# Decoder kernel on one core: context comparison taken batch by batch, context values spread among the first row pieces

## What was changed

Layer 0: the second batch's value tiles are computed one behind each key bank (four tiles) and one behind every second of the first eight row pieces (four tiles), in place of all before the row pieces. `mkv` is stored, and the second batch's keys are stacked, behind the DMAs of the first quad's maxima. Layer 1: all four tiles of the first batch are compared and searched before the second batch's queries are taken; each batch has its own gather semaphore, key transposes and split; the first batch's keys are turned (into `out_bank`) after the first comparison of the second batch, and the second batch's within the first row pieces (behind piece 11), split after the first quad's maxima, and stacked between the DMAs of the first two quads' maxima. ScalarE copies comparisons 2 and 3 before the second half of `xT`. TensorE's wait for ScalarE's banks (`act_free`) stands behind the leading row pieces and no longer at piece 4, in all three attentions. The load of the scatter targets in the experts' stage moves by one block.

```diff
-        argmax_ready, gathered = sem("argmax_ready"), sem("gathered")
+        argmax_ready, gathered = sem("argmax_ready"), [sem(f"gathered{b}") for b in range(B)]
+        keys_turned, keys_taken = sem("keys_turned"), sem("keys_taken")
...
-            def keys0(b):
+            def keys0(b, behind=lambda i: None):
                 for c in range(DC):
                     for n in range(S2 // 512):
                         natural(to_dve, 1, ctxT0, B * S2, c, b * S2 + n * 512)
+                        behind(c * (S2 // 512) + n)
...
-            keys0(1)
-            values0(S2 // P, B * S2 // P)
+            keys0(1, lambda i: values0(S2 // P + i, S2 // P + i + 1))
             mark["context_used"] = dr.n
-            mark["values0"] = ar.n
-            def attention(i, keys, ahead, second_half=lambda: None):
+            def late_values(r):
+                t = S2 // P + DC * (S2 // 512) + r // 2
+                if r % 2 and t < B * S2 // P:
+                    values0(t, t + 1)
+                    mark["values0"] = ar.n
+            def attention(i, keys, ahead, behind_row=lambda r: None):
...
-                    if r == 4:
-                        second_half()
-                        pe.wait_ge(act_free, ar.n)
                     row_piece(r)
+                    behind_row(r)
+                pe.wait_ge(act_free, ar.n)
+                if shared:
+                    pe.wait_ge(keys_taken, B)
...
-            attention(0, S2, lambda t: project(0, t))
+            attention(0, S2, lambda t: project(0, t), late_values)
...
-            attention(1, T, transpose_heads, lambda: transpose_by_dim(1))
+            attention(1, T, transpose_heads, lambda r: transpose_by_dim(1) if r == 3 else None)
...
-            compare(0)
-            compare(1)
+            def turn_keys(b):
+                pe.wait_ge(gathered[b], 16 * TJ)
+                wait(pe, keys_taken, b)
+                for j in range(TJ):
+                    t = b * TJ + j
+                    last = pe.transpose(out_bank[0:HD, j * P:(j + 1) * P], gath[:, t * 2 * HD:t * 2 * HD + HD], ident)
+                last.then_inc(keys_turned, 1)
+            for t in range(TJ):
+                compare(t)
             transpose_x(3, TT, TJ)
             queries(0, 1)
-            compare(2)
-            compare(3)
             pe.wait_ge(dve_free, dr.n)
-            for t in range(TJ, TT):
+            compare(TJ)
+            turn_keys(0)
+            for t in range(TJ + 1, TT):
                 compare(t)
-            for b in range(B):
-                pe.wait_ge(gathered, 16 * TT)
-                def emit(bank):
-                    for j in range(TJ):
-                        t = b * TJ + j
-                        last = pe.transpose(bank[0:HD, j * P:(j + 1) * P], gath[:, t * 2 * HD:t * 2 * HD + HD], ident)
-                    return last
-                to_dve(emit)
-            attention(2, T, lambda t: project(2, t))
+            attention(2, T, lambda t: project(2, t), lambda r: turn_keys(1) if r == 11 else None)
...
-            def split(src, p, scale, ready, ring=probs, of_bank=False):
+            def split(src, p, scale, ready, ring=probs, of_bank=False, taken=None):
...
-                if of_bank:
+                if taken is not None:
+                    rest.then_inc(keys_taken, 1)
+                    dve.wait_ge(keys_taken, taken)
+                elif of_bank:
...
-            take_queries(1)
-            own()
-            for t in range(TT):
-                if t in (1, 2):
-                    split_queries(1, t - 1)
+            def compared(t):
                 dve.wait_ge(act_free, mark["compared", t])
                 step(dve.max(top8[:, :], score_rows[t % 2]))
                 sync()
                 dve.max_index(idx8[:, t * 8:(t + 1) * 8], top8[:, :], score_rows[t % 2]).then_inc(argmax_ready, 1)
                 dve.wait_ge(argmax_ready, t + 1)
-            for b in range(B):
-                split(bank()[0:HD, :], [kparts(j, N)[0:HD, b * T:(b + 1) * T] for j in range(3)], 1.0, kparts_ready, of_bank=True)
-            attention(2, T, 4)
+            def split_keys(b, ring):
+                dve.wait_ge(keys_turned, b + 1)
+                split(out_bank[0:HD, :], [kparts(j, N)[0:HD, b * T:(b + 1) * T] for j in range(3)], 1.0, kparts_ready,
+                      ring, taken=b + 1)
+            for t in range(TJ):
+                compared(t)
+            take_queries(1)
+            own()
+            split_queries(1, 0)
+            compared(TJ)
+            split_keys(0, probs)
+            split_queries(1, 1)
+            for t in range(TJ + 1, TT):
+                compared(t)
+            attention(2, T, 4, lambda: split_keys(1, late_rests))
...
+            compared(2)
+            compared(3)
             for t in range(TJ, TT):
                 transposed(xT[:, :], t)
-            for t in range(2, TT):
+            for t in range(TJ, TT):
                 compared(t)
             act.wait_ge(att_sems[1]["values_placed"], QUADS)
-            act.wait_ge(gathered, 16 * TT)
             for b in range(B):
+                act.wait_ge(gathered[b], 16 * TJ)
                 gv = gath[:, :].rearrange("p (t c) -> p t c", t=TT)[:, b * TJ:(b + 1) * TJ, HD:2 * HD]
                 act.copy(v1[:, b * H:(b + 1) * H, :, 0:HD],
                          gv.unsqueeze(1).to_broadcast([P, H, TJ, HD])).then_inc(values_ready, 1)
-            act.wait_ge(kparts_ready, 4 * DC * B + B)
+            act.wait_ge(kparts_ready, 4 * DC * B + 1)
+            act.wait_ge(qparts_ready, 4 * DC * B)
...
-            for b in range(B):
-                for c in range(DC):
-                    third(qparts, slice(c * N + b * T, c * N + (b + 1) * T), qparts_ready)
+            def third_of_queries(b, c):
+                third(qparts, slice(c * N + b * T, c * N + (b + 1) * T), qparts_ready)
+            def third_of_keys(b, ring):
+                third([kparts(j, N) for j in range(3)], slice(b * T, (b + 1) * T), kparts_ready, ring, n=HD)
+            def gather(b):
+                for t in range(b * TJ, (b + 1) * TJ):
+                    pool.wait_ge(argmax_ready, t + 1)
+                    pool.indirect_dma_start(
+                        gath[:, t * 2 * HD:(t + 1) * 2 * HD], None, mkv_scr[b][:, :],
+                        bass.IndirectOffsetOnAxis(ap=idx8[:, t * 8:t * 8 + 1], axis=0)).then_inc(gathered[b], 16)
+            third_of_queries(0, 0)
+            third_of_queries(0, 1)
             pool.wait_ge(mkv_stored, 32)
-            for t in range(TT):
-                pool.wait_ge(argmax_ready, t + 1)
-                pool.indirect_dma_start(
-                    gath[:, t * 2 * HD:(t + 1) * 2 * HD], None, mkv_scr[t // TJ][:, :],
-                    bass.IndirectOffsetOnAxis(ap=idx8[:, t * 8:t * 8 + 1], axis=0)).then_inc(gathered, 16)
-            for b in range(B):
-                third([kparts(j, N) for j in range(3)], slice(b * T, (b + 1) * T), kparts_ready, n=HD)
-            attention(2, T)
+            gather(0)
+            third_of_queries(1, 0)
+            third_of_keys(0, probs)
+            third_of_queries(1, 1)
+            gather(1)
+            attention(2, T, lambda: third_of_keys(1, late_rests))
...
-            sp.wait_ge(dve_free, mark["context_used"])
-            sp.wait_ge(act_free, mark["values0"])
-            for c in range(B):
-                sp.dma_start(mkv_scr[c].rearrange("(s p) c -> p s c", p=P),
-                             mkv[:, c * 256:(c + 1) * 256].rearrange("p (s c) -> p s c", c=2 * HD)
-                             ).then_inc(mkv_stored, 16)
-            sp.wait_ge(mkv_stored, 32)
-            key_rows(1)
-            for c in range(DC):
+            def keys_of_second_batch(c):
+                if c == 0:
+                    sp.wait_ge(dve_free, mark["context_used"])
+                    sp.wait_ge(act_free, mark["values0"])
+                    for b in range(B):
+                        sp.dma_start(mkv_scr[b].rearrange("(s p) c -> p s c", p=P),
+                                     mkv[:, b * 256:(b + 1) * 256].rearrange("p (s c) -> p s c", c=2 * HD)
+                                     ).then_inc(mkv_stored, 16)
+                    sp.wait_ge(mkv_stored, 32)
+                    key_rows(1)
...
-            collect(0, half_free)
+            collect(0, half_free, keys_of_second_batch)
...
-                if j == 1:
+                if j == 2:
...
-            for g in range(HALVES_OF_HEADS):
-                stage_queries(g, 12 + g + 1)
-            for b in range(B):
+            def shared_keys(b):
                 sp.wait_ge(kparts_ready, 16 + b + 1)
                 for s, i in enumerate(K_PARTS):
                     sp.dma_start(kstack[s:EXTRA:SLOTS, b * T:(b + 1) * T],
                                  kparts(i, N)[0:HD, b * T:(b + 1) * T]).then_inc(k_staged[b], 16)
-            collect(2)
+            def second_batch_stacks(half):
```

(7 more changed lines are left out.)

## What the kernel has to compute

```python
# layer 0, cross attention: softmax over the 1024 context rows, with a mask
Q = query @ Wq.T; K = ctx @ Wk.T; V = ctx @ Wv.T        # in 16 heads of 16
out = softmax(where(mask, min, Q @ K.T / 4)) @ V
return out @ Wo.T
...
# layer 1, cross attention: every token picks one context row by its best score
qp = q @ Wq.T
scores = qp @ kv.T                                      # 512 x 1024 for each batch
idx = argmax(scores, axis=-1)
mem = take_along_axis(kv, idx)                          # 512 rows for each batch
mk, mv = split(mem @ Wkv.T)                             # 16 wide, shared by all heads
out = softmax(qh @ mk.T / 4) @ mv
return out @ Wc.T
```

## The kernel as it stood

| | before |
|---|---|
| median of three runs | 1032.23 us |
| the profiled execution | 1031.82 us, span 1030.0 us |
| TensorE (PE) busy | 887.3 us, 86% |
| VectorE (DVE) busy | 694.7 us, 67% |
| ScalarE (ACT) busy | 433.2 us, 42% |
| GpSimd (POOL) busy | 161.6 us, 16% |
| DMA | 77.56 MB, mean 75 GB/s |
| mean granted TensorE clock | 0.909 of full speed |

### One profiled run, no edit

One profiled execution on the slowest core, in us unless ns is written; L12 is line 12 of the kernel. 1 busy time (PEld: TensorE's weight loads), 2 busy tenths in 40 slices (PEclk: granted clock), 3 DMA queues, 4 the chain that ended last, 5 costly groups with the idle time before them and its releaser, 6 DMA issues. The chain is left out here.

```text
span 1030.0 us, 12035 instructions
## 1 busy us (share of the span) xinstructions
PE 887.3 (86%) x4054; PEld 403.7 (39%) x4054; DVE 694.7 (67%) x1142; ACT 433.2 (42%) x833; POOL 161.6 (16%) x194
## 2 busy tenths in 40 slices
PE   6988988899999988998999935999786799976896
PEld 2565653122222225555666611222232122234563
DVE  4667877788888626315661389887377788747965
ACT  0200321388888981222222321777522177752222
POOL 2200122000000000662111141000114000011211
PEclk9986998599999998999999955999898599988998
DMA  8780077300003249212111352212322000110001
GB/s 280 195 270 7 13 162 155 60 2 7 14 14 115 75 160 349 85 24 67 47 42 36 106 123 63 70 26 68 98 71 58 9 10 26 26 38 1 1 0 41
DMA packets 76885, 77.56 MB, mean 75 GB/s; under 512 B 26806, under 2 KB 62216, under 8 KB 76424
## 3 DMA queue, kind: packets, MB, share of 16 engines
q1 hardware_dynamic: 73324, 70.78, 24.5%
q0 software_dynamic: 2640, 5.26, 1.6%
q10 hardware_dynamic: 864, 0.79, 0.3%
HBM read 40.11 MB, written 10.19 MB: 49 GB/s over the span
## 5 line engine op out<-in xcount | busy, mean ns | idle before, releaser
L1044 DVE TENSOR_REDUCE negmax<-row_banks 128x1 f32<-128x1024 f32 (+1 forms) x256 | 300.9, 1215 | 64.3 <-PE row_banks L539 64.2
L539 PE MATMUL row_banks<-arena 100*128 100x512 bf16 (+1 forms) x512 | 210.2, 432 | 49.7 <-DVE negmax L1044 28.8
L551 PE MATMUL act_bank<-arena 99*128 99x512 bf16 x512 | 193.1, 391 | 7.0 <-DMA arena<-max_scr 3.6
L539 PEld LDWEIGHTS row_banks<-arena 100*128 100x128 bf16 (+1 forms) x512 | 48.0, 101 | 220.3 <-DVE negmax L1044 156.6
L325 PE MATMUL row_banks<-arena,parts 128*128 (+1 forms) x324 | 92.3, 425 | 0.5 <-ACT parts L1415 0.5
L1462 ACT ACTIVATE pool<-act_bank 128x512 f32<-128x512 f32 x128 | 70.8, 598 | 51.5 <-PE act_bank L551 51.3
L1462 ACT ACTIVATE pool<-act_bank,maskbias 128x512 f32<-128x512 f32 x128 | 81.3, 688 | 17.1 <-PE act_bank L551 17.0
L1462 ACT ACTIVATE xT<-act_bank,maskbias 128x512 f32<-128x512 f32 x128 | 80.7, 690 | 10.4 <-PE act_bank L551 9.8
L551 PEld LDWEIGHTS act_bank<-arena 99*128 99x128 bf16 x512 | 49.1, 99 | 83.3 <-ACT pool L1462 25.7
L1462 ACT ACTIVATE xT<-act_bank 128x512 f32<-128x512 f32 x128 | 70.2, 606 | 17.6 <-PE act_bank L551 17.5
L562 PE MATMUL out_bank<-xT,arena 128*32 128x512 f32 x512 | 68.2, 605 | 2.2 <-ACT xT L1462 2.2
(11 more groups left out here) (217 smaller groups left out, 1205.2 us busy)
## 6 DMA issues: line engine op xcount, KB each, us to landing
arena<-parts SPq DMA_DIRECT2D x138, 128.0 KB, 2.4
arena<-in_w SPq DMA_DIRECT2D x26, 512.0 KB, 6.4
arena<-parts SPq DMA_DIRECT2D x24, 256.0 KB, 7.6
arena<-wmat SPq DMA_DIRECT2D x28, 128.0 KB
xs_scr<-in_zeros SPq DMA_DIRECT2D x1, 2944.0 KB, 12.7
parts<-xs_scr SPq DMA_DIRECT2D x23, 128.0 KB, 2.0
arena<-in_table SPq DMA_DIRECT2D x4, 512.0 KB, 7.8
arena<-in_ctxT SPq DMA_DIRECT2D x1, 2048.0 KB, 13.3
```

The source lines that it names most:

```text
L539: last = pe.matmul(row_double[double % 2][:, half * 512:(half + 1) * 512], qstack[0:row_rows, u * T + t * P:u * T + (t + 1) * P], kstack[0 ...
L551: pe.matmul(act_bank[n % NS][:, :], kstack[0:KROWS - 1, keys_at(u, k * P, P)], qstack[0:KROWS - 1, u * T:(u + 1) * T], start=True, stop=Tr ...
L1044: dve.tensor_reduce(negmax[:, d * columns:(d + 1) * columns], row_double[n % 2].rearrange("p (c n) -> p c n", c=columns), X_AXIS, ALU.max, ...
```

## Forecast, written ahead of the run

The prediction took each attention's start as a chain of waits (projections or searches, stacking DMA, VectorE's first maxima, TensorE's scores), with TensorE busiest afterwards. It summed 1032.2 - 2 (context values) - 8 (comparison) = 1022.2 us, range 1017.5 to 1027.5.

## Timing with the edit

Change in run time: -1.0%.

The changed kernel takes 1021.8 us (median of four runs, 1019.64 to 1024.49) against 1032.34 us before on the same chip: a ratio of 0.9899, 95% interval 0.9874 to 0.9924, or 10.5 us less. The forecast was 1022.2 us, and the total lies within half a microsecond of it. The terms of its sum lie far from what was measured, as the two traces show when they are laid side by side.

A forecast was written before the change was run, and what follows sets the result against it.

The forecast's parts named there:

- layer 0's context part: Layer 0 context values: first maximum near 162, sixteen maxima of 18.65 us stretched by about 1.5 us; gain about 2 us.
- the comparison in layer 1: Layer 1 comparison: maxima start 8.5 us earlier, less 0.5 us for the second batch's keys; counted as 8 us.
- The first maximum should start near 162: Context values: VectorE's first maximum, at 165.2 before, starts near 162, with four value tiles between key banks, four between row pieces.
- The maxima start there: 8.5 us earlier.: Comparison: last copy and search end near 794.5, first batch's keys already stacked, so maxima start there instead of at 803.0.
- the way to a slower kernel: Comparison: TensorE idles about 5 us, clock falls to 1.2 GHz, some 20 us of work double in part; 1035 us, chance 0.06.
- the forecast chain: Comparison: searches 763 to 773, second queries by 776, four comparisons and key transposes to 791, last search near 794.5, then maxima.
- I charge 0.5 us: Comparison: second batch's gather, transposes and split, about 2 us of VectorE, fall beside the first quad; cost 0.5 us.

## Afterwards

### Why the prediction's total was right and its terms were wrong

The kernel became 10.5 us faster (1021.8 us against 1032.3 us), where 1022.2 us had been forecast as 2 us from layer 0's context part and 8 us from the comparison in layer 1. The cause is not the one that was forecast. The part of the change that reorders the argmax comparison, for which 8 us had been counted, nets nothing that the runs can tell from zero: all of the change without it took 1023.2 us (1021.2 to 1025.2) where the whole change took 1025.6 us (1021.2 to 1026.5) on the same chip (before: 1036.0 us), and the comparison part alone had a ratio of 0.999 (0.9974 to 1.0006). What made the kernel faster is two things of about the same size. One is the context part of layer 0, 6.9 us in the profile, for which 2 us had been counted; about half of it comes from a small store that no longer waits behind twelve bulk transfers. The other is a moved DMA load in the experts' stage, for which nothing had been counted: 3.5 us in the profile, and 6.9 us (4.7 to 9.2) by the times of a kernel with this move alone. An error of 8 us one way and errors of 5 us and 3.5 us the other way cancelled, so that the total's hit is luck.

- **"The first maximum should start near 162", a gain of about 2 us.** This step held as far as it went: VectorE's first row maximum moved from 165.2 to 162.6 us, and the negated maxima of the first quad (four heads) were ready 1.65 us earlier. The term that was left out is the DMA behind it. The maxima go through DRAM before TensorE can compute scores. In the kernel before, their store stood behind 12 stacks of the second batch's keys, with the DMA engines 70% busy, and returned after 4.9 us; with the stacks moved behind it, it returns after 1.5 us. With that move alone the context part got 3.2 us shorter. With the value tiles spread and the stacks left in place it got 3.2 us longer: the stacks then started 3.2 us later and the store returned after 8.9 us. The two halves of the change thus do not add: spreading is worth some 3.7 us (6.9 less 3.2) on top of the move and costs 3 us without it. This is where the forecast of the context part failed: the sum looked at TensorE and VectorE and put the moved DMAs at nothing without a reason. The Trainium skill says under "DMA: Bandwidth & Descriptors", Queues, rings and completion order, that each DMA engine consumes the descriptors of one issuing engine's ring in order; the trace agrees, with SyncE's 24 KB store returning after 8.9, 4.9 or 1.5 us as more or less of the stacks was still ahead of it.

- **The rest of the context part is TensorE's clock.** In both kernels the granted clock fell to 0.50 at about 171 us, while TensorE went at the pace of VectorE's maxima. Before, TensorE stood idle for 2.60 us just ahead of the first scores, and the first 8 us of scores ran at 1.2 GHz; after the change it had row pieces (the products that the maxima are taken of) to compute up to the first scores, and only their first 2 to 3 us ran so. That leaves about 2 us of the stage's 6.9 to the clock. It is not assured: in one further profile of the changed kernel the scores began at the same time but the clock rose 6.4 us later, and the context part gained 4.1 us instead of 6.9.

- **Nothing was counted for the target loads.** The change moves two small loads in the experts' stage by one block. They wait on SyncE for GpSimd's scatters, and the loads of the blocks' rows queue behind that wait, so that TensorE stood still for 3.27 us at 469.3 us. Moved alone, they made the stage 3.5 us shorter and the kernel's ratio 0.9933 (0.9911 to 0.9955), which is 6.9 us. The wait was 3.3 to 4.6 us in the four profiles with the early load, and in the two longest of them the clock fell at its end or 1 us behind; this is the likely reason for the difference, and it is not shown. The diff has this line; no work moves with it, and yet it is a third to a half of what was gained.

- **"The maxima start there: 8.5 us earlier."** The order of events was as foreseen: the first batch's keys were stacked before the last search ended, and the maxima followed it at once. Measured from the start of the stage, they began 4.7 us earlier. Of the missing 3.8 us, 2.8 begin with TensorE's wait of 6.03 us between its third and fourth comparison: the granted clock fell from 1.00 to 0.50, the fourth comparison took 6.49 us, and VectorE waited 2.70 us for its scores. This fall had been named as the way to a slower kernel, with 20 us of work to run in part at half speed. It came, and of the comparisons it touched only that one, because the clock was back 7 us after it fell. With six idle multiplies in the wait the clock stayed at 1.00, the comparison took 3.70 us and the maxima began 7.5 us earlier than before. With the clock held, then, the forecast chain was off by only 1 us. The Trainium skill, under "TensorE: Matmul & The Clock Gate", The HAM clock gate, has it that the throttled state is the default and that activity releases it; the trace agrees, in that this stretch is at 0.56 with the wait and at 1.00 with multiplies in it.

- **"I charge 0.5 us" for the second batch's keys.** This term was mis-sized by much: of the 4.7 us at the first maximum 1.5 us were left at the end of the attention, and with the clock held, 4.4 of 7.5, so about 3.1 us went in both. The split of the second batch's keys stands on VectorE between the first and the second quad's maxima, and TensorE computes the second quad's leading rows before it may begin the first scores: it waits 3.41 us there where it waited 1.23, and the time from the maxima's store to the first scores grew from 5.5 to 7.2 us. The clock then stays at 1.2 GHz for 9.5 us of scores instead of 6.5, which by half of the difference is an estimated 1.5 us more.

- **The last stage lost 2 us.** In all four profiles of kernels with the reordered comparison the last feed-forward stage was 1.8 to 2.1 us longer, with one fall of the clock for 3.4 us (at 946.0 us in the changed kernel, at 954.8 us with the comparison part alone) that none of the four profiles without it, and not the one before, has. At half speed this fall is an estimated 1.7 us, nearly all of the loss. The instructions there are the same. Why it falls there with the comparison part and not without it is open: no run tests it.

### What to carry to other kernels

When transfers are moved in an issuing engine's program, ask which small transfer on the critical path stood behind them: here a 24 KB store that held the scores back cost 1.5, 4.9 or 8.9 us by what was ahead of it, and an issuer's wait that stood ahead of loads nobody thought of cost 3.3 to 4.6 us. A reordering that lets TensorE idle for 6 us in a stretch that never idled is to be charged with the slower work behind it, and filling the wait is cheap to try: six idle multiplies gave back 2.5 to 2.9 us. Work that is deferred "beside" a stage should be followed to the in-order instruction that waits behind it, and a total that comes out right is no proof of its terms until each has been looked up in the trace.

### What the runs showed that had not been expected

- Two halves of a change can have opposite signs alone and add up to more than both: with the stores and stacks later the context part took 3.2 us less, with the value tiles spread 3.2 us more, with both 6.9 us less.
- A wait can be worth more in the times than in one profile: 3.5 us in the stage against one trace, 6.9 us in the ratio. The kernel before had times from 1031.32 to 1040.78 us in 26 runs on one chip; with the target loads moved alone, five runs lay between 1027.82 and 1028.68 us. The move does not take all of the unevenness away: four runs of the whole change, which has it too, lay between 1021.24 and 1026.52 us.
- With the same instructions and the same start of the scores (188.9 us), the clock rose at 191.6 us in one profile of the changed kernel and at 198.0 us in another, a difference of 2.8 us for the stage.
